# The first batch's row maxima sent ahead of stack loads, and a shorter lead, in an attention kernel with routed experts

**Trace summary.** How to read it: one execution, slowest core, us unless ns; L and a number is a source line. 1 busy time by engine, 2 the same in 40 slices (tenths; PEclk the granted TensorE clock), 3 DMA queues, 4 the chain that set the end, 5 groups by cost and what they waited for, 6 DMA issues and landing times. The chain is left out here.

```text
span 1006.2 us, 18753 instructions
## 1 busy us (share of the span) xinstructions
PE 953.1 (95%) x6840; PEld 362.2 (36%) x6840; DVE 871.3 (87%) x1905; ACT 706.1 (70%) x1394; POOL 248.9 (25%) x272
## 2 busy tenths in 40 slices
PE   3969999999999999999999999999999889999993
PEld 1112323232333323332323333232322246678673
DVE  5969999999898999999999989999998479927697
ACT  2048878788787888787788878787878675344455
POOL 3002031322313030313122230303011000066376
PEclk8579999999999999999999999999999999999997
DMA  5743536355454635353545546353501070421475
GB/s 160 205 78 117 117 117 137 121 114 158 119 137 112 148 120 118 117 118 119 135 136 110 153 116 151 116 131 117 107 23 34 1 213 13 167 50 41 143 216 163
DMA packets 105084, 119.99 MB, mean 119 GB/s; under 512 B 14304, under 2 KB 85344, under 8 KB 104992
## 3 DMA queue, kind: packets, MB, share of 16 engines
q1 hardware_dynamic: 101008, 110.51, 40.9%
q0 software_dynamic: 2480, 6.64, 2.7%
q10 hardware_dynamic: 1504, 1.64, 0.5%
HBM read 61.86 MB, written 56.10 MB: 117 GB/s over the span
## 5 line engine op out<-in xcount | busy, mean ns | idle before, releaser
L700 DVE TENSOR_REDUCE neg_max<-max_ps 128x1 f32<-128x512 f32 x1024 | 650.1, 679 | 60.4 <-PE max_ps L455 54.1
L585 ACT ACTIVATE probs<-ring_ps 128x512 f32<-128x512 f32 x1024 | 540.4, 601 | 150.6 <-PE ring_ps L473 150.4
L455 PE MATMUL max_ps<-k_main,q_main 64*128 64x512 bf16 x1024 | 379.0, 393 | 12.3 <-DMA q_main<-qk_rows 11.0
L473 PE MATMUL ring_ps<-q_tail,k_tail 64*128 64x512 bf16 x1024 | 318.0, 378 | 9.1 <-DMA q_tail<-max_part 9.1
L463 PE MATMUL ring_ps<-q_main,k_main 64*128 64x512 bf16 x1024 | 308.7, 381 | 1.7 <-ACT probs L585 1.2
L484 PE MATMUL pv_ps<-probs,v_ones 128*32 128x512 f32 x2048 | 272.8, 605 | 0.8 <-ACT probs L585 0.8
L463 PEld LDWEIGHTS ring_ps<-q_main,k_main 64*128 64x128 bf16 x1024 | 70.0, 94 | 270.9 <-ACT probs L585 223.9
L455 PEld LDWEIGHTS max_ps<-k_main,q_main 64*128 64x128 bf16 x1024 | 95.8, 94 | 133.7 <-DVE neg_max L700 80.2
L473 PEld LDWEIGHTS ring_ps<-q_tail,k_tail 64*128 64x128 bf16 x1024 | 95.1, 95 | 25.3 <-DMA q_tail<-max_part 9.6
L365 POOL TENSOR_TENSOR z_stage<-z,attn_out 128x512 f32<-128x512 f32 x15 | 19.4, 1295 | 296.8 <-issue 274.4
L484 PEld LDWEIGHTS pv_ps<-probs,v_ones 128*32 128x32 f32 x2048 | 40.3, 108 | 79.5 <-ACT probs L585 49.0
(11 more groups left out here) (181 smaller groups left out, 814.0 us busy)
## 6 DMA issues: line engine op xcount, KB each, us to landing
qk_rows<-part SPq DMA_DIRECT2D x93, 384.0 KB, 3.3
q_main<-qk_rows SPq DMA_DIRECT2D x62, 256.0 KB
k_main<-qk_rows SPq DMA_DIRECT2D x62, 256.0 KB
sum_rows<-zero_row SPq DMA_DIRECT2D x16, 512.0 KB, 3.4
x1T<-sum_rows SPq DMA_DIRECT2D x32, 256.0 KB, 3.5
x_rows<-z SPq DMA_DIRECT2D x16, 272.0 KB, 3.4
z<-in_L_attn_x SPq DMA_DIRECT2D x16, 256.0 KB, 8.6
out<-y_fb SPq DMA_DIRECT2D x16, 256.0 KB, 2.5
```

The lines of the kernel that those rows point to most:

```text
L455: nc.tensor.matmul(max_ps[:, n % BANKS, :], q_main[c][rows, pair, t * P:(t + 1) * P], k_main[c][rows, pair, :], start=True, stop=True).the ...
L473: nc.tensor.matmul(exp_bank(b, n), k_tail[c][rows_of(j % 2), 2 * g + j // 2, t * P:(t + 1) * P], q_tail[c][rows_of(j % 2), 2 * g + j // 2, ...
L585: nc.scalar.activation(probs[u % 2][:, j, :], exp_bank(b, n), ACT.Exp, scale=SCALE).then_inc(exp_done, 1)
L700: nc.vector.tensor_reduce(neg_max[pair // HP][:, parity_of(slot), pair % HP, t:t + 1], max_ps[:, n % BANKS, :], AX.X, ALU.max, negate=True ...
```

**Timings so far.**

| what | before |
|---|---|
| median of 3 runs | 1009.9 us (1007.58 to 1010.37) |
| profiled execution: time / span | 1008.22 us / 1006.2 us |
| TensorE matmul busy | 953.1 us (95%) |
| VectorE busy | 871.3 us (87%), of it 650.1 us the row maxima (1024, 679 ns each) |
| ScalarE busy | 706.1 us (70%), of it 540.4 us the exponentials (1024, 601 ns each) |
| granted TensorE clock 25 to 60 us / 65 us on, attention | 0.50 / 1.00 |
| first tail product starts | 61.2 us |
| last reduction of a row maximum starts | 767.1 us |

**Task.**

```python
qkv = jnp.einsum('bse,ef->bsf', x, w_qkv)
qkv = qkv.reshape(b, s, 3, H, D).transpose(2, 0, 3, 1, 4)   # b=16, s=512, H=16, D=8
q, k, v = (qkv[0], qkv[1], qkv[2])
scores = jnp.einsum('bhsd,bhtd->bhst', q, k) * scale
attn = jax.nn.softmax(scores, axis=-1)
out = jnp.einsum('bhst,bhtd->bhsd', attn, v)
out = out.transpose(0, 2, 1, 3).reshape(b, s, e)
x = _layernorm(x + jnp.einsum('bse,ef->bsf', out, w_out))
x = _layernorm(x + ffn(x))                                   # experts, not touched
```

**Patch.** The rows of the first batch's first half are issued ahead of the second batch's stack loads. Every set of rows goes in three transfers of two rows each instead of six of one row. `LEAD` is 11 instead of 12, so that the maxima of one unit move from ahead of the loop into it; ahead of the loop the transposition of the first half's maxima stands after 34 maxima instead of after 40. Seven side tasks move one unit later.

```diff
-LEAD = 12
+LEAD = 11
-    AT = {"norm1": 2, "outT": 3, "max1": 4, "proj": 6, "q": 7, "k": 9, "norm0": 10, "max0": 12, "v": 14}
+    AT = {"norm1": 2, "outT": 3, "max1": 5, "proj": 7, "q": 8, "k": 10, "norm0": 11, "max0": 13, "v": 15}
     def maxima_for(b, c, u):
         if u < H - LEAD:
-            return b, c, (u + LEAD) // 2
+            return b, c, (u + LEAD) // 2, (u + LEAD) % 2 * 2
         if b < BATCH - 1:
-            return b + 1, 1 - c, (u - (H - LEAD)) // 2
+            return b + 1, 1 - c, (u + LEAD - H) // 2, (u + LEAD - H) % 2 * 2
         def rows(b, c, half):
             sp.wait_ge(mpart3, 2 * b + half + 1)
-            for parity in range(2):
-                for n in range(PARTS):
-                    row = RG * parity + TAIL + n
-                    sp.dma_start(q_tail[c][row:row + 1, half * HP:(half + 1) * HP, :],
-                                 max_part[half][HP * ST * parity:HP * ST * (parity + 1), n, :]).then_inc(mrow_in[half], 16)
+            for n in range(PARTS):
+                row = TAIL + n
+                sp.dma_start(q_tail[c][row:row + RG + 1:RG, half * HP:(half + 1) * HP, :],
+                             max_part[half][:, n, :]).then_inc(mrow_in[half], 16)
...
         sp.wait_ge(tails_set, 4)
+        rows(0, 0, 0)
         stack_load(sp, 1, 1, 0, (0, 1))
         stack_load(sp, 1, 1, 1, (0, 1))
-        rows(0, 0, 0)
...
-                pe.wait_ge(mrow_in[u // (UNITS // 2)], 96 * b + 96)
+                pe.wait_ge(mrow_in[u // (UNITS // 2)], 48 * b + 48)
...
-        for pair in range(LEAD // 2):
-            if pair == 0:
+        for m in range(LEAD):
+            if m == 0:
                 pe.wait_ge(first_in, 64)
-            elif pair == SOON:
+            elif m == 2 * SOON:
                 stacks_ready(0, 0, 0)
-            elif pair == HP:
+            elif m == 2 * HP:
                 stacks_ready(0, 0, 1)
-            for t in range(ST):
+            for i in range(2):
                 for slot in range(2):
-                    score_max(0, 0, pair, t, slot)
-            if pair == HP:
-                pe.wait_ge(misc_rd, PRO - 1)
-                t_max(0, 0, spare_bank)
+                    score_max(0, 0, m // 2, m % 2 * 2 + i, slot)
+                if m == 2 * HP and i == 0:
+                    pe.wait_ge(misc_rd, PRO - 1)
+                    t_max(0, 0, spare_bank)
...
-        for pair in range(LEAD // 2):
-            for n in range(2 * ST):
-                maximum(0, pair, n // 2, n % 2)
-            if pair == HP:
-                max_rest1(0, 0, spare_bank)
-                max_part2(0, 0, PRO - 1)
+        for m in range(LEAD):
+            for n in range(4):
+                maximum(0, m // 2, m % 2 * 2 + n // 2, n % 2)
+                if m == 2 * HP and n == 2:
+                    max_rest1(0, 0, spare_bank)
+                elif m == 2 * HP and n == 3:
+                    max_part2(0, 0, PRO - 1)
+            if m == 2 * HP:
                 max_part3(0, 0)
...
-                    if u >= UNITS - 2:
-                        first_norm(u - DRAIN + 2)
+                    if u >= UNITS - 3:
+                        first_norm(u - 2)
```

More of the change, by code:

```diff
@@ L498, in _ @@
         pe.wait_ge(load_ident, 16)
-        for pair in range(LEAD // 2):
-            if pair == 0:
+        for m in range(LEAD):
+            if m == 0:
                 pe.wait_ge(first_in, 64)
-            elif pair == SOON:
+            elif m == 2 * SOON:
                 stacks_ready(0, 0, 0)
-            elif pair == HP:
+            elif m == 2 * HP:
                 stacks_ready(0, 0, 1)
-            for t in range(ST):
+            for i in range(2):
                 for slot in range(2):
-                    score_max(0, 0, pair, t, slot)
-            if pair == HP:
-                pe.wait_ge(misc_rd, PRO - 1)
-                t_max(0, 0, spare_bank)
+                    score_max(0, 0, m // 2, m % 2 * 2 + i, slot)
+                if m == 2 * HP and i == 0:
+                    pe.wait_ge(misc_rd, PRO - 1)
+                    t_max(0, 0, spare_bank)
         def chunk(b, c, u, i, ahead):
-            t = u % 2 * 2 + i
             score_exp(b, c, u, 2 * i)
             if ahead is not None:
-                score_max(*ahead, t, 0)
+                score_max(*ahead[0:3], ahead[3] + i, 0)
             score_tail(b, c, u, 2 * i)
@@ L520, in chunk @@
             if ahead is not None:
-                score_max(*ahead, t, 1)
+                score_max(*ahead[0:3], ahead[3] + i, 1)
             score_tail(b, c, u, 2 * i + 1)
@@ L551, in body @@
                 ahead = maxima_for(b, c, u)
-                if ahead is not None and ahead[2] % HP == 0 and u % 2 == 0:
+                if ahead is not None and ahead[2] % HP == 0 and ahead[3] == 0:
                     stacks_ready(ahead[0], ahead[1], ahead[2] // HP)
@@ L614, in e_max @@
             if b >= 1:
-                act.wait_ge(mrow_in[half], 96 * b)
+                act.wait_ge(mrow_in[half], 48 * b)
             nc.scalar.copy(max_part[half][:, 0, :], bank[0:HALF * ST, 0:P]).then_inc(mpart1, 1)
@@ L798, in body @@
                     if ahead is not None:
-                        maximum(ahead[0], ahead[2], u % 2 * 2 + t // 2, t % 2)
+                        maximum(ahead[0], ahead[2], ahead[3] + t // 2, t % 2)
                     if task.startswith("norm"):
```

**Estimate beforehand.** The prediction took TensorE's wait for the row transfer into q_tail as the bound where the change acts. 11.4 us gained at the first tail product, less 0.4 us in the loop, gave 998.9 us, range 995 to 1003.5 us.

**Outcome.** New time over old: 0.9957, so close to no change.

The kernel with the change took 1004.8 us (median; 1002.33 to 1006.05) beside 1008.74 us for the kernel before on the same chips: ratio 0.9957, 95% interval 0.9942 to 0.9973. It is faster by 3.9 us, about a third of the 11.0 us that were forecast, and 1004.8 us lies outside the range 995 to 1003.5 us.

A forecast was written before the change was run, and what follows sets the result against it.

The forecast's parts named there:

- the 11.0 us that were forecast: Whole kernel: 11.4 us gained at the first tail product, less 0.4 us for maxima moved into the loop.
- the start: Ahead of the loop: the first tail product moves from 61.2 to about 49.8 us, 11.4 us earlier.
- The sum: Whole kernel: 11.4 us less at the first tail product, 0.4 us more in the loop, 11.0 us less in all.
- one term for the loop: In the loop: four maxima move in, costing at most 2.4 us, taken as 0.4 us.
- the wait of 9.06 us: Ahead of the first tail product: TensorE stands still until the rows land in q_tail; this was to nearly vanish.
- four maxima fewer ahead: Ahead of the loop: 44 instead of 48 maxima, so the first unit starts about 2.4 us earlier, at 49.0 us.
- nine maxima between the transposition and the loop: Between 45.96 and 51.37 us: nine maxima at 0.60 us each, so the transposition moves to about 42.4 us.
- 1.9 us of slack: Steady loop: of 2.9 us slack, rows needed one unit sooner lose 2.9 us; three issues fewer regain 1.9 us.
- the count of the forecast: Steady loop before the change: the last rows landed at about 215.73 + 3.1 + 1.7 = 220.5 us.
- The strongest way to the other side: In the loop: landings of 3.6 us or colliding moved projections give back 12 us or more, 1011 us; slower had 0.03.

**Why the prediction was wrong.**

**The main cause.** The kernel became 3.9 us faster and not 11, because the change made every batch of the loop 0.46 us longer (46.96 instead of 46.50 us), 6.5 us in all by the traces, of the 12.4 us that the start gained. The 0.46 us are one wait of TensorE. The maxima are laid in three PSUM banks by their number within the batch; 64 leaves a remainder of 1, so the first maximum of a batch takes the bank of the last one of the batch before and must wait for VectorE's reduction of just that one. With a lead of 12 units this happened in unit 4, behind the unit with the transposition outT, which takes TensorE 3.1 us, so that VectorE was through: a wait of 0.03 us. With a lead of 11 it happens in unit 5, behind a plain unit of 2.5 us, in which VectorE needs 2.48 us for its four reductions: a wait of 0.47 us. Two kernels show this by themselves. With the three banks counted on across batches, and nothing else changed, the period fell to 46.49 us, the loop became 6.96 us shorter, and the time fell to 998.72 us (ratio to the kernel before 0.9889): 11.5 us less than the 1010.22 us of the kernel before beside it, close to the 11.0 us that were forecast, though in part by luck, as the start alone came out 1.0 us off. With outT and norm1 one unit later and the lead left at 11, the period fell to 46.51 us and the time to 997.3 us (0.9877).

**The step that failed.** The sum had one term for the loop: four maxima moved in, at most 2.4 us once, taken as 0.4 us. That cost is nil: with the lead of 11 and outT later the loop took 738.61 us, 738.75 us before. What the sum left out was a term multiplied by the batches. The first maximum's product and VectorE's end were both in the trace before, at 210.96 and 207.51 + 3.39 = 210.90 us, 0.06 us apart: so small a margin at a wait that the change moves to another unit was the sign to read. The price could be estimated from the same trace: in a plain unit that began at 223.31 us VectorE's reductions began at 223.74 us, 0.43 us later; four of them take 2.48 us, so that they end 2.91 us after the unit's start, 0.41 us after its 2.50 us are over. Fifteen times that is about 6.2 us, beside the 6.5 us of the traces.

**The start was right in mechanism, and a little small in size.** The forecast said that the rows' transfers, once issued ahead of the sixteen stack loads, would end the wait of 9.06 us, and that four maxima fewer ahead would bring 2.4 us more; together 11.4 us. It was 12.4 us (61.22 to 48.80 us). The loop began 3.0 us earlier (51.37 to 48.38 us) and not 2.4 us, and the tail product followed 0.4 us behind its start and not 0.8 us. The forecast also counted nine maxima between the transposition and the loop, where the trace before has eight and an idle time of 0.75 us; its pace of 0.60 us per maximum holds (five took 3.00 us), so that little came of it: the transposition ran 3.9 us earlier (45.96 to 42.04 us) and not 3.6 us. With the rows put back behind the loads, and all else of the change kept, the first tail product came at 60.73 us after a wait of 10.95 us, and the kernel took 1015.9 us (ratio 1.0063). The order of the transfers is what brings the gain; the shorter lead alone is worth 2.8 us there (51.56 against 48.80 us), and going from six transfers to three at most 0.5 us when they stand behind the loads. The Trainium skill, "DMA: Bandwidth & Descriptors", section "Queues, rings and completion order", says that each DMA engine consumes its descriptors in ring order; the trace agrees in so far as three small transfers, issued by 53.5 us behind the sixteen loads, let the tail product start only at 60.7 us.

**The rows in the loop were in time.** The forecast kept 1.9 us of slack for rows that are needed one unit sooner. No tail product waited for a transfer (idle time ahead of it 0.0 us in the whole run). By the count of the forecast, with the landing of 1.7 us from the kernel before, the last rows land at 208.15 + 1.1 + 1.7 = 211.0 us for a tail product at 212.39 us: an estimate of 1.4 us of slack.

**The strongest way to the other side was too large and wrong in cause.** It named late rows or colliding projections, 0.4 us or more in each of some 30 half batches, 12 us or more in all and a time of 1011 us. The loop did lose in every batch, but 0.46 us in the whole batch, 6.5 us in all, and the time stayed 3.9 us under that of the kernel before. With the lead put back to 12 and all seven side tasks left in their new units the period was 46.50 us: the moved projections cost nothing.

**A second, smaller loss is only partly settled.** In the profiled execution of the changed kernel TensorE's clock stood at half (1.2 GHz) from about 797 to 807 us, from the last transposition of the attention on, and the stretch from the end of the loop to the first table load took 3.1 us longer. By the two traces 12.4 - 6.5 - 3.1 = 2.8 us are left of the gain; by the medians of all executions it is 3.9 us. The idle times of TensorE there, 0.80 and 0.97 us ahead of the fall and 0.68 us just behind its start, were the same in the kernel before, where the clock stayed up. The fall was also there in both kernels with a lead of 12 (1.9 us) and in the one with the rows back behind the loads (2.0 us), and not in the two in which the lead is 11 and the wait is gone. Executions of one kernel differ by as much: the six of the changed kernel span 1000.5 us at a mean granted clock of 0.975 to 1004.2 us at 0.970, and the profiled one, 1003.5 us at 0.970, is among the long ones; with the banks counted on the profiled one spans 994.9 us at 0.974 and the other three 996.9 to 997.6 us at 0.970 to 0.972. That speaks for a fall that belongs to the execution and not to the kernel, but where in the other executions the clock was low is not shown, and it was not tried to move the fall by itself. It does not explain the period of the loop, where the granted clock was 1.00 in every kernel.

**What to carry to other kernels.**

When a change moves work by one unit against a ring of buffers, look up every wait of the ring at its wrap, not only at its usual distance: a ring of 3 over 64 tiles that starts anew in each batch has one wait at distance 1, and it is free only as long as a slow unit stands ahead of it. Count such a ring on across batches. Where a wait has a margin of a few hundredths of a microsecond in the trace before and the change moves it, what it costs in its new place, times the number of batches, belongs in the sum. And a small transfer that gates the compute goes ahead of bulk loads in its queue: here that alone was worth 11.9 us.

**What the runs showed of the hardware.**

- The time of a small transfer behind bulk loads does not follow its own issue: six transfers issued from 52.89 to 56.65 us let the tail product start at 61.22 us, three issued from 51.77 to 53.5 us at 60.73 us. The six landed 4.2 to 5.4 us after their issue, the same transfers in the loop 1.7 us after it (median).
- Ahead of the loop, TensorE ran 0.60 us per maximum at a granted clock of 0.50 (1.2 GHz), and the clock rose only after the loop had begun: products of 0.63 us until 52.2 us and of 0.38 us from 52.6 us on, with the loop begun at 48.4 us. The earlier start thus did not bring the higher clock with it. The time at half clock after the first tail product differed: 2.8 us in the kernel before, which had stood still for 9.06 us ahead of it, 3.7 us in the changed kernel, and 5.7 us with the rows back behind the loads.
- TensorE and VectorE are so close to balance in this loop (2.50 us of TensorE and 2.48 us of VectorE in a plain unit) that one wait of 0.47 us is not made good in the rest of the batch. The Trainium skill, "PSUM — Partial Sum Buffer", section "Summary: rules for kernel authors", says for reading PSUM while a matmul runs to aim at a different bank and to guard with semaphores by bank; here the guard of the first maximum of a batch cost 0.47 us where its bank was the one just being read, and nothing with the banks counted on.
